# A decoder layer on one Trainium2 core: attention units regrouped to 4 heads x 512 queries, with other matrix work put between attention steps

## The chip, the core and the metric

One core of a Trainium2 chip runs the whole layer in one launch. The time is device time in microseconds (us), from the start of the program to its end. Engines: TensorE multiplies matrices (its results land in PSUM, eight banks of 128 partitions x 512 fp32 values), VectorE (DVE) and ScalarE (ACT) work elementwise and read PSUM, GpSimd (POOL) works on SBUF alone, and SP's queue issues DMAs. Each engine runs its instructions in order; they wait for each other through semaphores. TensorE's clock has two levels, 1.2 and 2.4 GHz; the profile gives the granted clock as a share of the higher.

## The reference

Two batches of 1024 tokens with 512 features go through a self-attention (16 query heads and 4 key-value heads of 32 features, no mask), a cross-attention (16 heads, 2048 context keys, masked) and a mixture of 8 experts with one expert per token. After each comes a residual sum and a layer norm.

```python
q, k, v = x @ wq.T + bq, x @ wk.T + bk, x @ wv.T + bv   # in heads
x = layernorm(x + softmax(q @ k.T * scale) @ v @ wo.T + bo)
scores = where(mask == 1, -1e9, Q @ K.T / sqrt(32))     # Q of x; K, V of the context
x = layernorm(x + softmax(scores) @ V @ Wo.T + bo)
probs = softmax(x @ router_w + router_b)
y = max(probs) * (x @ expert_w[argmax(probs)] + expert_b[argmax(probs)])
x = layernorm(x + y)
```

All inputs are fp32 but the mask, which is int32. In this data only one group of 256 keys per batch is not masked; the kernel finds it at run time, and has a branch for masks with more, which is not taken here, neither before nor after.

## The kernel before, in words

**Precision.** Queries and keys are stored in three parts of 32 rows (a high part, a low part, the high part again, or high, high, low), so that one product over 96 rows of type fp32r gives the scores. A 97th row subtracts the row's maximum: the queries carry the maximum there, the keys -1. Everything else is multiplied in fp32, which the trace records as two matmuls for one product.

**Front.** 24 jobs (4 blocks of 512 tokens, each with a key, a value and four query jobs) project x. ScalarE makes the high part of a key or query job (L633), VectorE the low part (L1165), SP stores each job in three DMAs (L218) to DRAM, from buffers for two jobs. Value jobs are stored too (L240).

**Self-attention.** A unit is one head with 1024 queries. Its queries, keys and values are loaded (L222 to L224). The row maxima come first: TensorE makes 16 tiles of 128 queries x 512 keys (`self_max`, L823), VectorE reduces each (L1134), TensorE turns the result (L816), ScalarE copies it (L623), and SP puts it into row 96 of the queries by a DMA (L230). This is done two units ahead. Then a loop over 8 chunks of 128 keys: two score tiles of 512 queries (L798), one exp of 1024 (L640), two products with the values (L809). The stationary operand of the product is 32 values and 32 ones, 64 columns; the two halves of the queries go to PSUM partitions 0 to 63 and 64 to 127 of one bank, so the sums over keys come out of the same product. TensorE's order is written out: scores of chunk c, products of chunk c-1, one max tile pair of the unit two ahead. The units run in loops of four. ScalarE copies a unit's result (L648) and GpSimd stores it (L536). Beside this GpSimd compares the mask with 1 (L551) and stores it, and VectorE looks for groups of keys not masked (L1176); GpSimd reduces their flags over partitions (L566). Context keys and values are projected between units 23 and 24.

**Between the attentions** (`out_stage`) sums and results are loaded again; VectorE inverts and scales them (L1117, L1286); TensorE makes the output projection (L956); GpSimd adds the bias to the residual (L580); VectorE adds, normalizes (L1262 to L1280), with the square root on ScalarE (L706); TensorE turns the rows (L922) and projects the queries of the cross-attention (L936), which are split and stored as in the front.

**Cross-attention.** 32 units of one head, 1024 queries and 256 keys. The mask comes into the scores by products with minus 2^100 times the identity, four of 128 columns to a score tile (L802), two of 256 to a max tile (L985, after the two of L982).

**Tail.** The second output stage with the router (L946), the choice of the expert for each token, a scatter of the tokens into tiles by expert (L601), 20 tiles of expert products (L1094), and a scatter to the output (L608).

```python
for c in range(QT + 1):                       # TensorE, L865 on, shortened
    scores(BANK_S + 2 * (c % 2), kst[:, g, :], g, c)
    weighted(vst[:, g, c - 1, :], (c - 1) % 2, c == 1, c == QT)
    self_max(u + 2, buf2, c)
```

## Time and profile before

| | |
|---|---|
| median of 3 runs | 1481.13 us (1477.61 to 1481.64) |
| the profiled execution: its span | 1477.3 us, 16756 instructions |
| TensorE busy | 1218.0 us (82%), mean granted clock 0.906 |
| VectorE, ScalarE, GpSimd busy | 638.7, 452.6, 234.1 us |
| share of the chain that ended last | TensorE 61%, DMA 18%, SP's queue 11%, ScalarE 3%, waiting for nothing shown 3%, VectorE 2%, GpSimd 1% |

The profiled execution's own time is not among the three runs; its span stands 3.8 us below their median. The stages, from the span's start: front to 202 us, self-attention to 625, context projection to 697, self-attention to 816, first output stage to 1034, cross-attention to 1227, second output stage to 1340, tail. The chain of waits follows the last instruction back, at each step to what released it. In a timeline, instructions that follow each other and are alike are merged: "x2" and the time from the first's start to the last's end; matmuls overlap, so the distance between starts tells the rate. In square brackets stands how long the engine was idle before and what ended it.

### The profile page before, as it was taken

How to read it: one execution, taken by the hardware profiler on the slowest of the kernel's cores; microseconds unless marked ns; L12 is line 12 of the kernel's file. 1: busy time of each engine (PE TensorE's matmuls, PEld its weight loads, DVE VectorE, ACT ScalarE, POOL GpSimd, SP SyncE). 2: the span in 40 equal slices, each digit the busy share in tenths (PEclk: the TensorE clock that was granted, in tenths of full speed). 3: DMA queues.
4: the chain of work that ended last, by engine and by line, in shares of the span. 5: the costliest groups of instructions: out<-in, count | busy, mean ns of one | idle time of the engine just before them, and what ended most of it. 6: DMA issues, size and time to landing. Idle time of an engine off the chain costs nothing.

```text
span 1477.3 us, 16756 instructions
## 1 busy us (share of the span) xinstructions
PE 1218.0 (82%) x4728; PEld 564.6 (38%) x4728; DVE 638.7 (43%) x1141; ACT 452.6 (31%) x594; POOL 234.1 (16%) x215
## 2 busy tenths in 40 slices
PE   8633869999999999966999787942998898892896
PEld 4211424444444434442443343411664564440442
DVE  0001447777777766513662343102443342552353
ACT  0000025455555454402545111100443344021111
POOL 4000003334444000000000211000000000333122
PEclk9875979999999999987999899975998999996898
DMA  7325335554553354334224464332444345647331
GB/s 247 112 96 139 100 114 154 167 160 150 160 166 121 100 180 161 87 85 115 86 64 121 119 161 158 123 128 91 132 129 128 105 129 158 160 132 271 105 111 57
DMA packets 150368, 195.07 MB, mean 132 GB/s; under 512 B 68870, under 2 KB 97158, under 8 KB 148258
## 3 DMA queue, kind: packets, MB, share of 16 engines
q1 hardware_dynamic: 136036, 137.61, 33.1%
q0 software_dynamic: 14272, 56.72, 10.5%
q8 instruction: 31, 0.51, 0.1%
q14 instruction: 29, 0.24, 0.1%
HBM read 116.05 MB, written 79.02 MB: 132 GB/s over the span
## 4 chain that ended last, share of the span: by engine, by line
PE 61%; DMA 18%; SPq 11%; ACT 3%; issue 3%; DVE 2%; POOL 1%; POOLq 0%; DVEq 0%; ACTq 0%
PE ps L809 20%; PE ps L823 9%; PE ps L798 9%; PE ps L956 6%; DMA q_sc<-lo 6%; SPq L218 5%; PE ps L1094 5%; DMA xq_sc<-lo 5%; ACT probs L640 2%; PE ps L982 2%; PE ps L985 2%; SPq L240 2%; PE ps L802 2%; DMA qst<-m_row 2%; DMA vst<-xv_sc 1%
## 5 line engine op out<-in xcount | busy, mean ns | idle before, releaser
L1134 DVE TENSOR_REDUCE m_part<-ps 128x1 f32<-128x512 f32 x512 | 329.6, 685 | 193.8 <-PE ps L823 193.1
L640 ACT ACTIVATE probs<-ps 128x1024 f32<-128x1024 f32 x320 | 323.9, 1021 | 235.5 <-PE ps L798 193.7
L809 PE MATMUL ps<-probs,vst 128*64 128x512 f32 x1280 | 340.6, 619 | 7.7 <-ACT probs L640 7.5
L798 PE MATMUL ps<-qst,kst 97*128 97x512 f32 x640 | 231.1, 427 | 42.3 <-DMA qst<-m_row 29.0
L823 PE MATMUL ps<-kst,qst 96*128 96x512 f32 x512 | 194.9, 461 | 21.9 <-DVE m_part L1134 21.2
L536 POOL DMA_DIRECT2D att_sc<-o_stage x64 | 35.0, 547 | 835.3 <-ACT o_stage L648 813.5
L823 PEld LDWEIGHTS ps<-kst,qst 96*128 96x128 f32 x512 | 82.4, 193 | 211.0 <-DVE m_part L1134 199.3
L798 PEld LDWEIGHTS ps<-qst,kst 97*128 97x128 f32 x640 | 120.0, 193 | 99.9 <-issue 52.5
L852 PE MATMUL ps<-xw 128*128 128x512 f32 x160 | 90.9, 719 | 53.9 <-DMA vst<-v_sc 26.6
L1345 DVE TENSOR_REDUCE m_slot<-ps 128x2 f32<-128x512 f32 x128 | 83.3, 686 | 117.1 <-PE ps L985 116.1
L809 PEld LDWEIGHTS ps<-probs,vst 128*64 128x64 f32 x1280 | 66.5, 136 | 129.9 <-issue 107.2
L982 PE MATMUL ps<-kst,qst 96*128 96x256 f32 x256 | 67.3, 350 | 36.1 <-issue 21.9
L551 POOL TENSOR_SCALAR big<-big 128x2048 bf16<-128x2048 int32 x16 | 86.1, 5379 | 14.4 <-DMA big<-mask_dram 9.2
L956 PE MATMUL ps<-xw,big 128*128 128x512 f32 x128 | 66.4, 680 | 22.5 <-DVE big L1262 22.5
L936 PE MATMUL ps<-xw 128*128 128x512 f32 x128 | 62.6, 645 | 16.5 <-DVE lo L1296 13.1
L1094 PE MATMUL ps<-xw,big 128*128 x160 | 73.7, 605 | 0.0
L852 PEld LDWEIGHTS ps<-xw 128*128 128x128 f32 x160 | 36.5, 234 | 96.2 <-issue 70.9
L956 PE MATMUL ps<-xw 128*128 128x512 f32 x128 | 59.8, 624 | 8.0 <-DVE xw L1286 8.0
L1165 DVE SCALAR_TENSOR_TENSOR lo<-ps,bq_s,hi 128x512 fp32r<-128x512 f32 x16 | 12.0, 751 | 121.3 <-ACT hi L633 121.3
L1296 DVE SCALAR_TENSOR_TENSOR lo<-ps,xbq_s,hi 128x512 fp32r<-128x512 f32 x16 | 12.0, 751 | 114.9 <-ACT hi L696 114.9
L623 ACT ACTIVATE m_row<-ps 8x128 fp32r<-8x128 f32 x64 | 17.0, 266 | 142.4 <-PE ps L816 131.6
L982 PEld LDWEIGHTS ps<-kst,qst 96*128 96x128 f32 x256 | 43.0, 211 | 42.6 <-issue 32.5
(154 smaller groups left out, 901.8 us busy)
## 6 DMA issues: line engine op xcount, KB each, us to landing
big<-mask_dram POOLq DMA_DIRECT2D x16, 1024.0 KB, 5.1
att_sc<-o_stage POOLq DMA_DIRECT2D x64, 256.0 KB, 4.3
qst<-q_sc SPq DMA_DIRECT2D x32, 384.0 KB, 3.7
kst<-k_sc SPq DMA_DIRECT2D x32, 384.0 KB, 4.7
qst<-xq_sc SPq DMA_DIRECT2D x32, 384.0 KB, 3.8
q_sc<-hi SPq DMA_DIRECT2D x32, 256.0 KB
mask_sc<-big POOLq DMA_DIRECT2D x16, 512.0 KB, 2.9
xq_sc<-hi SPq DMA_DIRECT2D x32, 256.0 KB
```

The costliest lines, as they stand in the source:

```text
L218: sp.dma_start(rows[c], src.bitcast(F32)).then_inc(done, 16)
L551: nc.gpsimd.tensor_scalar(mask_b[:, par, :], mask_i[:, par, :], 1.0, None, ALU.is_equal).then_inc(s["mask_eq"], 1)
L640: nc.scalar.activation(probs[:, c % 2, :].rearrange("p (a b) -> p a b", a=2), ps[:, BANK_S + 2 * (c % 2):BANK_S + 2 * (c % 2) + 2, :], ACT ...
L798: last = mm(ps[:, bank + half, :], st_buf[:, c * P:(c + 1) * P], qst[:, q_buf, cols], start=True, stop=True)
L809: last = mm(ps[64 * half:64 * half + 64, BANK_O, :], v_buf, probs[:, par, half * 512:half * 512 + 512], start=first, stop=stop, skip_group ...
L823: mm(ps[:, BANK_A + half, :], qst[0:96, buf, i * P:(i + 1) * P], kst[0:96, buf, half * 512:half * 512 + 512], start=True, stop=True).then_ ...
L852: last = mm(ps[:, bank, :], w, xt[:, k, t * 512:(t + 1) * 512], start=(k == 0), stop=(k == KC - 1))
L956: last = mm(ps[:, n % products, :], onum[a][t % 2][:, k, i * P:(i + 1) * P], w[:, k, :], start=(k == 0), stop=(k == KC - 1))
L982: mm(ps[:, bank, i * GK:(i + 1) * GK], qst[0:96, q_buf, (2 * f + i) * P:(2 * f + i + 1) * P], keys, start=(i == 0), stop=True, skip_group_ ...
L1094: mm(ps[:, n % 4, :], xsT[:, n % 2, k, :], xw[:, ds(expert * (KC * D) + k * D, D)], start=(k == 0), stop=True, skip_group_check=True)
L1134: nc.vector.reduce_max(m_part[:, k // 2, k % 2:k % 2 + 1], ps[:, BANK_A + k % 2, :], AX.X).then_inc(s["s_amax"], 1)
L1345: nc.vector.reduce_max(m_slot[:, 2 * f:2 * f + 2], ps[:, BANK_A + f % 2, :].rearrange("p (i k) -> p i k", i=2), AX.X)\
```

## The change

A unit is now 4 heads (that share keys and values in the self-attention) x 512 queries: 16 units of 8 steps and 16 units of 2 steps, 160 steps in all, all written out with no loops. In one step TensorE makes four max tiles for a step 10 ahead (3 ahead in the cross-attention), four score tiles in three banks, then the four products of the step before, and in every second step four products with ones for the sums over keys of two steps. The values' operand is now 32 columns, and the four heads write partitions 0, 32, 64 and 96 on of one bank. GpSimd adds the exps of two steps (128 x 512 at a time) so that the sums are made once for two.

The other matrix work stands in a table `FILL[s, w]`: w = 0 before the products of step s, w = 1 behind them; all of it shares one bank. So are placed: query jobs 3 to 15 (step 5 of a unit, behind the products), output projections of the self-attention (`WO`), turning their rows (`TR`), query jobs 16 to 31, context keys and values (`CK`, `CV`), turning the mask (`MT`), output projections of the cross-attention (`XWO`), their turning and the router (`TR1`, `RO`), and turning the maxima (`T`). Only 11 jobs stand ahead of the first step (`FRONT`), with ten groups of max tiles between them. Twelve jobs remain behind the last step (`LAST`). ScalarE, VectorE, GpSimd and SP walk through the same steps in the same order. Values stay in SBUF.

The sums of units 0 to 14 go to DRAM, come back over 128 partitions, are inverted, go to DRAM and come back spread over 32 partitions a head; from unit 15 on VectorE inverts them in place, in parts of 128 x 128. GpSimd multiplies (`scaled`), adds biases (`with_bias`) and normalizes (`norm`). The square root of the norms is `spread`, on ScalarE, for two rows at a time. The mask's flags are now made on ScalarE, two sums of 256 in each of the first 64 steps (`mask_sums`). The masked scores take one product of 512 columns with a mask turned beforehand. The zeros for the tail's tiles are stored at the start. The tail is unchanged but for the router, whose logits come out with tokens on partitions.

```diff
-            def weighted(v_buf, par, first, stop):
-                for half in range(2):
-                    last = mm(ps[64 * half:64 * half + 64, BANK_O, :], v_buf, probs[:, par, half * 512:half * 512 + 512],
-                              start=first, stop=stop, skip_group_check=True)
-                return last
...
+def group_at(s):
+    if s <= 117:
+        return s + 10
+    if 125 <= s <= 127 or s >= NSELF:
+        return s + 3 if s + 3 < NSTEP else None
+    return None
...
+FRONT = [("K", 0), ("Q", 0), ("K", 1), ("Q", 1), ("V", 0), ("V", 1), ("Q", 2), ("g", 0), ("g", 1), ("K", 2), ("g", 2), ("g", 3),
+         ("V", 2), ("g", 4), ("g", 5), ("K", 3), ("g", 6), ("g", 7), ("V", 3), ("T", 0), ("g", 8), ("g", 9)]
...
+    for v in range(3, 16):
+        put(v - 3, 5, 1, ("Q", v))
+    for t in range(3):
+        for i in range(4):
+            put(4 * t + 5, i, 0, ("WO", t, i))
+            put(4 * t + 5, 4 + i, 0, ("TR", t, i))
+        for i in range(4):
+            put(4 * t + 6, 1 + i, 0, ("Q", 16 + 4 * t + i))
...
+            def pair_sum(q, h):
+                pool.wait_ge(s["exp"], 4 * (2 * q + 1) + h + 1)
+                pool.wait_ge(s["pv"], 2 * q + 1)
+                nc.gpsimd.tensor_tensor(probs[slot(2 * q)][:, h, :], probs[slot(2 * q)][:, h, :], probs[1][:, h, :], ALU.add).then_inc(s["dadd"], 1)
...
+                if n == 66:
+                    pool.wait_ge(s["grp_ok"], 1)
+                    nc.gpsimd.partition_all_reduce(grp_r[:, :, :].rearrange("p b g -> p (b g)"),
+                                                   grp_m[:, :, :].rearrange("p b g -> p (b g)"), P, RMAX).then_inc(s["grp_all"], 1)
...
+            def spread(job):
+                r = residual(job)
+                act.wait_ge(s["o_ag"], r + 1)
+                if r >= 5:
+                    act.wait_ge(s["o_rs"], r // 2 - 1)
+                nc.scalar.activation(sd[:, r % 4 - 1:r % 4 + 1], mv[:, r % 4 - 1:r % 4 + 1, 1], ACT.Sqrt, bias=eps_s[:, 0:1]).then_inc(s["o_sd"], 1)
...
+            def exps(n):
+                for h in range(4):
+                    act.wait_ge(s["sc"], 4 * n + h + 1)
+                    if n % 2 and n >= 3:
+                        act.wait_ge(s["dadd"], 4 * ((n - 3) // 2) + h + 1)
+                        if h == 0:
+                            act.wait_ge(s["pv"], n - 1)
+                    if n % 2 == 0 and n >= 4 and h == 0:
+                        act.wait_ge(s["den"], (n - 4) // 2 + 1)
+                    nc.scalar.activation(probs[slot(n)][:, h, :], ps[:, (4 * n + h) % 3, :], ACT.Exp, scale=SCALE).then_inc(s["exp"], 1)
...
+            def mask_sums(n):
+                i, quarter = n // 4, n % 4
+                act.wait_ge(s[f"mi_in{n % 4}"], 16 * (n // 4 + 1))
+                for g in range(2):
+                    if n:
+                        act.wait_ge(s["m_scan"], 2 * n + g - 2)
+                    nc.scalar.activation(junk[(2 * n + g) % 3], mask_i[:, n % 4, g * GK:(g + 1) * GK], ACT.Square, bias=minus1[:, 0:1],
+                                         accum_out=grp[:, i, 2 * quarter + g:2 * quarter + g + 1]).then_inc(s["m_scan"], 1)
...
+            def score_tile(n, h):
+                u, c = STEPS[n]
+                k, t = u % 4, 4 * n + h
+                bank = t % 3
+                if t >= 3:
+                    pe.wait_ge(s["exp"], t - 2)
+                if u < 16:
+                    mm(ps[:, bank, :], kst[0:R + 1, k * S + c * P:k * S + (c + 1) * P], qst[0:R + 1, u % 3, h, :], start=True, stop=True)\
+                        .then_inc(s["sc"], 1)
...
+            def products(n):
+                u, c = STEPS[n]
+                if c == 0:
+                    pe.wait_ge(s["oev"], u) if u else pe.wait_ge(s["mi_free"], NF)
+                    if u == 16:
+                        pe.wait_ge(s["mi_free"], JOB["CV", 3] + 1)
+                pe.wait_ge(s["exp"], 4 * n + 4)
+                for h in range(4):
+                    if u < 16:
+                        v = vall[:, u // 8, c * P + u % 4 * DH:c * P + u % 4 * DH + DH]
+                    else:
+                        col = c * 512 + (u % 4 * 4 + h) * DH
+                        v = vall[:, 0 if u < 24 else 2, col:col + DH]
+                    last = mm(ps[h * DH:(h + 1) * DH, BANK_O, :], v, probs[slot(n)][:, h, :], start=(c == 0), stop=(c == chunks(u) - 1),
+                              skip_group_check=True)
+                last.then_inc(s["pv"], 1)
...
+            def sums(q):
+                u, c = STEPS[2 * q]
+                if c == 0 and u:
+                    pe.wait_ge(s["lev"], u)
+                pe.wait_ge(s["dadd"], 4 * q + 4)
+                for h in range(4):
+                    last = mm(ps[h * DH:(h + 1) * DH, BANK_L, :], ones[:, 0:DH], probs[slot(2 * q)][:, h, :], start=(c == 0),
+                              stop=(c == chunks(u) - 2), skip_group_check=True)
+                last.then_inc(s["den"], 1)
...
+                    for what, j in (("a", 0), ("s", 0), ("a", 1), ("s", 1), ("s", 2), ("a", 2), ("s", 3), ("a", 3)):
+                        if what == "s":
+                            score_tile(n, j)
+                        elif g is not None:
+                            max_tile(g, j)
+                for job in FILL[n, 0]:
+                    job_at(job)
+                if 1 <= n <= NSTEP:
+                    products(n - 1)
+                if n % 2 and 3 <= n <= NSTEP + 1:
+                    sums((n - 3) // 2)
+                for job in FILL[n, 1]:
+                    job_at(job)
+            pe.wait_ge(s["mi_free"], NL)
...
+                if u >= 1 and u - 1 <= 14 and n < NSELF + 8:
+                    w = u - 1
+                    if c == 2:
+                        sp.wait_ge(s["lev"], w + 1)
+                        sp.dma_start(den_sc[w, :].rearrange("(h t) -> h t", h=4), dn[0:P:DH, w % 2, :]).then_inc(s["dn_st"], 16)
+                        sp.wait_ge(s["dn_st"], 16 * w + 16)
+                        sp.dma_start(dcomp[:, :], den_sc[w, :].rearrange("(p t) -> p t", p=P)).then_inc(s["dc_ld"], 16)
+                    if c == 4:
+                        sp.wait_ge(s["rc"], w + 1)
+                        sp.dma_start(rec_sc[w, :].rearrange("(p t) -> p t", p=P), rcomp[:, :]).then_inc(s["rc_st"], 16)
+                        sp.wait_ge(s["rc_st"], 16 * w + 16)
+                        sp.wait_ge(*((s["att_ok"], w) if w else (s["f_ebd"], 32)))
+                        for h in range(4):
+                            sp.dma_start(bc[h * DH:(h + 1) * DH, :], rec_sc[w:w + 1, h * 512:(h + 1) * 512].broadcast_to([DH, 512])).then_inc(s["bc_ld"], 16)
...
+            def low(job):
+                kind, a = job
+                n, m = HEADNO[job], JOB[job]
+                dve.wait_ge(s["j_hi"], n + 1)
+                if n >= 2:
+                    dve.wait_ge(s[f"st{n % 2}"], stored(n - 2))
+                bias = bk_s[:, 0:1] if kind == "K" else xbk_s[:, a:a + 1] if kind == "CK" else (bq_s if a < 16 else xbq_s)[:, a % 4:a % 4 + 1]
+                nc.vector.scalar_tensor_tensor(out=lo[:, n % 2, :], in0=ps[:, job_bank(m), :], scalar=bias, in1=hi[:, n % 2, :].bitcast(F32),
+                                               op0=ALU.add, op1=ALU.subtract).then_inc(s["mi_free"], 1)
```

## Rows read from the trace of the kernel before

**Rows 1.** Stage table: stretch, its length, busy us per engine, clock, DMA share, GB/s.
```profile
core 0: us, PE busy (x) PEld busy (x) DVE busy (x) ACT busy (x) POOL busy (x), PEclk, DMA share, GB/s
0.00:202.40 202.40, 117.51 (x322) 59.33 (x322) 37.78 (x58) 15.17 (x22) 15.73 (x26) 0.79 0.42 135
202.40:625.50 423.10, 418.22 (x1561) 170.86 (x1561) 291.52 (x495) 212.38 (x240) 113.09 (x72) 1.00 0.47 146
...
816.00:1034.50 218.50, 142.52 (x353) 65.54 (x351) 56.66 (x106) 22.79 (x43) 20.96 (x17) 0.80 0.43 132
```
**Rows 2.** Chain of waits in the front: start us, us, what.
```profile
33.98 12.39 DMA q_sc<-lo
49.13 13.76 DMA q_sc<-lo
...
190.47 11.76 DMA qst<-m_row
```
**Rows 3.** DMA issues: count, KB each, median us to landing.
```profile
q_sc<-hi SPq DMA_DIRECT2D x32, 256.0 KB
...
xs_sc<-zeros POOLq DMA_DIRECT2D x8, 774.0 KB, 4.2
```
**Rows 4.** Timeline of TensorE, one self-attention chunk: start, us, line, operation, count.
```profile
347.32 0.63 PE L798 MATMUL ps<-qst,kst 97*128 97x512 f32 x2
347.80 0.28 PE L816 MATMUL ps<-ident,m_fin 128*8 128x128 f32 x1
348.00 1.08 PE L809 MATMUL ps<-probs,vst 128*64 128x512 f32 x4
349.01 0.73 PE L823 MATMUL ps<-kst,qst 96*128 96x512 f32 x2
...
350.12 0.65 PE L809 MATMUL ps<-probs,vst 128*64 128x512 f32 x2
```
**Rows 5.** Chain of waits from the cross-attention to the tail: start us, us, what.
```profile
1084.33 1.87 PE ps L809 x8
...
1145.21 1.84 DMA qst<-m_row
...
1287.45 6.87 PE ps L956 x16
...
1337.60 0.30 DVE lg L1376
```
**Rows 6.** Timeline of ScalarE and VectorE in the self-attention.
```profile
344.66 1.95 ACT L640 ACTIVATE probs<-ps 128x1024 f32<-128x1024 f32 x2
...
349.54 1.29 DVE L1134 TENSOR_REDUCE m_part<-ps 128x1 f32<-128x512 f32 x2 [0.37 <-PE ps L823]
```
**Rows 7.** Groups of instructions: count, busy us, mean ns of one, idle before.
```profile
L1165 DVE SCALAR_TENSOR_TENSOR lo<-ps,bq_s,hi 128x512 fp32r<-128x512 f32 x16 | 12.0, 751 | 121.3 <-ACT hi L633 121.3
...
L633 ACT ACTIVATE hi<-ps,bq_s 128x512 fp32r<-128x512 f32 x16 | 11.0, 687 | 145.3 <-DMA q_sc<-lo 85.8 <-DMA k_sc<-hi 44.3 <-PE ps L852 15.1
...
L1117 DVE RECIPROCAL den_s<-den_s 128x128 f32<-128x128 f32 x4 | 3.8, 948 | 0.0
...
L663 ACT ACTIVATE hi<-ps,xbk_s 128x256 fp32r<-128x256 f32 x8 | 3.5, 474 | 35.2 <-DMA xv_sc<-big 29.9 <-PE ps L889 5.3
...
L706 ACT ACT_TABLE_LOAD x2 | 2.6, 1283 | 0.0
```
**Rows 8.** GpSimd's adds: timeline, then their line (ns least/median/most, starts).
```profile
826.00 4.92 POOL L580 TENSOR_TENSOR big<-big,bo_s 128x512 f32<-128x512 f32 x4 [9.41 <-issue]
...
L580 POOL TENSOR_TENSOR big<-big,bo_s x16: 1250/1262/1823, 826.0 to 918.9; 128x512 f32<-128x512 f32 x16
L580 POOL TENSOR_TENSOR xw<-xw,bo_s x16: 1262/1268/1279, 1257.8 to 1316.2; 128x512 f32<-128x512 f32 x16
```
**Rows 9.** Timeline of TensorE in the cross-attention.
```profile
1092.34 0.48 PE L798 MATMUL ps<-qst,kst 97*128 97x512 f32 x1
...
1093.40 0.48 PE L982 MATMUL ps<-kst,qst 96*128 96x256 f32 x2
...
1093.87 0.48 PE L982 MATMUL ps<-kst,qst 96*128 96x256 f32 x2
```

More of the change, by code:

```diff
@@ L598, in _ @@
+            scaled(31)
+            for i in range(4):
+                with_bias(28 + i)
+            for i in range(4):
+                norm(28 + i)
+            pool.wait_ge(s["sc"], 4 * NSTEP)
+            nc.gpsimd.memset(eb_s.bitcast(F32), 0.0).then_inc(s["f_ebz"], 4)
             pool.wait_ge(s["f_zero"], 16 * 8)
@@ L1369, in per_expert @@
+            for part in range(4):
+                inverse(31, part)
+            for job in LAST:
+                if job[0] == "XWO":
+                    summed(job)
+                    if job[2] % 2:
+                        inverse_spread(job)
+                elif job[0] == "RO":
+                    logits(job)
             def per_expert(v):
```

1976 lines of the change are left out of this document (976 added, 1000 removed).

## The prediction

> **What bounds the kernel now.** I read the stage table first, then the chain of waits, then the timelines inside a stage. The profiled span is 1477.3 us, 3.8 below the median of the runs (1481.13); the sum below is made against the span and 3.8 is added at the end. No single engine bounds the whole. In the first 202 us TensorE works 117.5 us at a mean clock of 0.79, and between the two attentions (816 to 1034.5) 142.5 of 218.5 us at 0.80 [rows 1]: there the kernel waits for stores. Two jobs of the front are stored in 49.13 − 33.98 = 15.2 us, 7.6 us for the 768 KB of one job (three stores of 256 KB, [rows 3]), and the first row of maxima, issued behind such stores, lands after 11.76 us [rows 2]. In the self-attention TensorE is busy 418 of 423 us at clock 1.00 [rows 1]: TensorE's stream is the bound there, 2.12 us for one head, 1024 queries and 128 keys (348.00 to 350.12, [rows 4]). So the change can win in three places: the stores' waits, the products of the attention, and the clock.
>
> **Self-attention steps.** A new step is two old half-steps: four max tiles, four score tiles, four products. Two full tiles without a change of array shape are 0.48 us apart (347.32 to 347.80), so 0.24 each; four with the changes into and out of the column tiles take 1.11 (349.01 to 350.12), so the changes cost 0.15; two heads in two column groups take 1.01 (348.00 to 349.01) for four records [rows 4]. New: 8 × 0.24 + 0.15. The four heads now write four column groups of 32. No row shows four groups. Ends: side by side, 1.01; two at a time, 1.87, as eight records in two groups cost in the cross stage [rows 5]. I take 1.01, because in the timeline two groups lie wholly beside each other and nothing there limits the number to two; below 1.01 there is nothing, as two passes of 512 columns remain. The sums over keys, every second step, follow at once in the same shape: 1.87 − 1.01 = 0.86, upper end 1.72. Steps: 3.08 and 3.94, mean 3.51; 128 × 3.51 = 449. Max tiles have two banks, and a reduction takes 0.645 (1.29 for two, [rows 6]); the fourth tile of a step waits for the second reduction, about 0.2: 26. ScalarE stays under this: exps of 1024 follow each other at 0.97 [rows 6]; 256 elements cost 0.687 − 0.474 = 0.21 [rows 7], so 512 take about 0.97 − 0.43 = 0.54, 2.2 a step. In 64 steps two mask sums of 256 elements come to it, between 0.47 and 0.69 each [rows 7]: 3.1 to 3.6 of a step of 3.51 plus its jobs.
>
> **Other matrix work in self.** A projection or output job is four fp32 products, 6.87/2 = 3.44 us at full clock [rows 5]. 25 query, 12 output and 8 context jobs: 45 × 3.44 = 155. Transposes and mask turns (12, 16 and 8 small jobs, 0.25 to 0.86 by their columns): 18. None is hidden on TensorE; all of it took TensorE time before too, but there at 0.79 and 0.80 of the clock and between waits.
>
> **New waits, by place.** (1) 13 query jobs stand behind the products of step 5. Their high part (0.69) and low part (0.75) [rows 7] put VectorE in the low part while the next step's max tiles want reductions: 1.2 each, 16; the other 16 jobs stand before the products, 0.5 each, 8. (2) The row of maxima of the next unit is issued behind that job's stores (7.6 us) on the same queue: it lands some 11 us after step 6 began, where the next unit wants it after 9: 2 × 13 = 26, and 12 for the three units with four query jobs in a row. Lower end 0.5 a unit, upper end 11.8, the front's row [rows 2]. (3) Sums go to DRAM, come back, are inverted, go again. SP waits for each landing, VectorE for the second; while SP also waits for the mask sums, this reaches TensorE in seven units, about 1.1 each: 8. (4) The square root now stands between exps, so each of 16 pairs of rows pays two table loads of 1.283 [rows 7] on ScalarE, and waits for VectorE's statistics before it. Six fall here, some 2.5 us each of next step's scores held up: 15 (range 0 to 18). The Trainium skill, ScalarE: Activation LUTs, section Table sets: the hidden batching unit, says to batch calls by table set because exp to sqrt and back costs two loads of about 2.7 us. By it all 16 pairs would cost about 85 us of ScalarE instead of 41; the trace's 1.283 decides. (5) GpSimd's partition reduction stands between adds and changes its code twice; the first add after it in the old kernel came 9.41 us late with nothing to wait for [rows 8]: 2 × 9.4, less what slack there is, 18. Sum 16 + 8 + 26 + 12 + 8 + 15 + 18 = 103.
> GpSimd's adds: four in 4.92 us [rows 8]. After the products of an even step are done, 3.1 us into the odd one, they end at 8.4; TensorE wants them at 10.0. Hidden, with 1.6 us left; the longest add was 1.823 [rows 8], and four of these would end at 10.8.
> Self: 449 + 26 + 155 + 18 + 103 = **751**.
>
> **Front.** Only two key jobs and one query job have to be stored before the first max tile. First matrix work at about 7 us as now; three jobs' stores of 7.6 end near 45, and GpSimd's eight zero stores (774 KB each, [rows 3], formerly in the self stage) push them to about 52; loads to 57; but the row of unit 0 is issued behind four more jobs' stores and the reductions of ten groups, 57 + 4 × 7.6 = 88, row and issue 9: **97**, instead of 202 (190.47 + 11.76, [rows 2]). Range 80 to 120.
>
> **Cross.** Score tiles were 1.06/2 = 0.53, max pairs 0.47 [rows 9]. A unit of two steps: 8 × 0.53 + 8 × 0.47 + 0.30 + 2 × 1.01 + 0.86 + 0.25 = 11.4; the two old ones took 12.2. × 16 = 183. 20 jobs × 3.44 = 69; 28 small ones 24. The row of maxima, 1.84 from issue to landing [rows 5], is wanted at the next step: 1.0 × 16. Eight square roots 20. VectorE takes 5.2 for reductions and 4 × 0.948 for reciprocals [rows 7] a unit, under 11.4. Sum **312**.
>
> **Close and tail.** The last unit's adds 4.9, sums 1, copies 1, reciprocals 3.8, scale 1.3, then four jobs 13.8 and row norm, transposes and router 8, with some 5 at the half clock (1.2 GHz) after the gap: **39**. From the logits on nothing changes: 1477.3 − 1337.6 [rows 5] = **140**.
> Sum: 97 + 751 + 312 + 39 + 140 = 1339, with 3.8 **1343 us**, 9% below before.
>
> **Rivals.** *A, slower: the column groups go two at a time.* Each product group and each sum then costs 0.86 more: (160 + 80) × 0.86 = 206, of which some 30 replaces waits counted above: 1343 + 176 = 1519. It decides when 138 of these 176 come, that is when four groups lose over 78% of what they have over two. For: no row shows four. Against: two are fully side by side. Chance 0.12.
> *B: GpSimd becomes the bound.* Its adds run beside ScalarE's writes to the same buffers and VectorE's reductions all the time. At 1.823 a pair of steps is late by 0.8 us, 64 × 0.8 = 51: about 1394; at twice 1.23, 9.8 + 3.1 against 10.0, 2.9 late, 64 × 2.9 = 186: 1529. For: the one long add. Against: 31 others within 1.25 to 1.28. The Trainium skill, GPSIMD Engine Reference, section Engine selection, advises VectorE for elementwise work, GpSimd being about twice as slow with two inputs, and names a shared SBUF interface; the old rows show one such slow add, so it stays a rival. Chance 0.13.
> *C: SP's single order.* All loads, stores and waits for landings stand in one list, so one late landing delays the next row. At 9 us more in each of 13 units, 117: 1460. For: the front's row. Against: TensorE waited for no row in the old self stage, busy 418 of 423 us [rows 1]. Chance 0.13.
> *D: more overlap than I sum.* With half of the waits and the max wait gone and a front of 80: 1343 − 52 − 13 − 18 − 17 = 1243, at best 1190. Chance 0.12.
>
> **How the numbers follow.** The forecast has 0.50. The range 1210 to 1480 takes in C, B at its low price, most of D, the bounds of the front and of the rows; outside are A and B's upper end, and the best of D. 0.3% is about what a measurement can tell. Faster: forecast 0.50, D 0.12, C 0.11, B 0.09; same 0.02; slower 0.16 (A 0.12, rests of B and C).
>
> **What would show it.** In the profile after: eight product records starting within some 0.03 us of each other in fours, 1.0 us for a group; odd steps near 3.9; the add near 1.23; first score at 80 to 120; waits of TensorE for the row below 3 us; table loads of 1.283 some 32 times. A product group of 1.9, adds over 1.65, or the row's wait leading the list of waits would make it wrong.

## The result and the profile after

The kernel after takes 1454.95 us (four runs, 1452.99 to 1458.08) where the kernel before, run beside it, takes 1480.68: a ratio of 0.9843, 95% interval 0.9821 to 0.9865. It is faster by 1.6%, less than a fifth of the 9% forecast. The profiled span is 1451.2 us, 112 over the 1339 of the sum.

The page of the kernel after (busy time and share of each engine; the chain that ended last by engine and by line):

```profile
span 1451.2 us, 15321 instructions
PE 1157.4 (80%) x5000; PEld 553.7 (38%) x5000; DVE 628.0 (43%) x1092; ACT 559.1 (39%) x1161; POOL 606.7 (42%) x495
...
PE 52%; DMA 22%; DVE 7%; SPq 6%; issue 5%; ACT 4%; POOL 4%; POOLq 0%; DVEq 0%; ACTq 0%
DMA qst<-m_row 11%; PE ps L946 8%; PE ps L1072 8%; PE ps L987 7%; PE ps L965 6%; PE ps L1040 5%; PE ps L1200 5%; PE ps L997 3%; SPq L327 3%; DMA k_sc<-area 2%; DMA rec_sc<-rcomp 2%; DVE m_part L1226 2%; PE ps L951 2%; DMA qst<-q_sc 2%; POOL area L695 2%
```

The line to see is the first of the chain by line: the transfer of the row of maxima (qst<-m_row) is the largest single piece, 11% of the span; before, it had 2% of the chain, 11.76 us of that in the front [rows 2]. The stage table of the kernel after, cut where the first score, the first cross score, the last step's end and the last logits stand:

```profile
core 0: us, PE busy (x) PEld busy (x) DVE busy (x) ACT busy (x) POOL busy (x), PEclk, DMA share, GB/s
0.00:118.40 118.40, 70.73 (x227) 41.22 (x228) 34.83 (x56) 6.61 (x9) 13.44 (x33) 0.81 0.58 200
118.40:940.50 822.10, 685.41 (x3095) 314.93 (x3094) 367.55 (x617) 398.22 (x881) 384.88 (x302) 0.91 0.29 88
940.50:1265.00 324.50, 268.64 (x1261) 131.04 (x1260) 158.45 (x259) 127.14 (x214) 142.00 (x107) 0.94 0.30 86
1265.00:1316.70 51.70, 40.22 (x160) 24.31 (x158) 14.51 (x30) 9.50 (x15) 31.09 (x19) 0.71 0.01 3
1316.70:1451.20 134.50, 92.42 (x264) 42.19 (x264) 52.62 (x130) 17.63 (x42) 35.34 (x36) 0.84 0.37 126
```

| stage | forecast | measured | off by |
|---|---|---|---|
| front | 97 | 118.4 | +21 |
| self | 751 | 822.1 | +71 |
| cross | 312 | 324.5 | +12 |
| close | 39 | 51.7 | +13 |
| tail | 140 | 134.5 | -5 |

In the self stage TensorE idles for 822.1 - 685.4 = 137 us and its clock is 0.91; the first 423 us of the old one had 5 us idle and 1.00 [rows 1]. What it idles for stands in the waits of the whole run (who waited for whom, total, times, longest; the first line lies wholly in the self stage) and, for one unit boundary, in SP's and TensorE's timelines:

```profile
PE ps L946 <- DMA qst<-m_row: 90.1, 14, 14.4
ACT area L826 <- POOL area L695: 12.4, 7, 8.7
```
```profile
275.08 1.77 SPq L327 DMA_DIRECT2D q_sc<-area  x3
278.08 0.36 SPq L363 DMA_DIRECT2D area<-mask_dram  x1
278.48 0.81 SPq L356 DMA_DIRECT2D qst<-m_row  x1
286.63 0.35 SPq L344 DMA_DIRECT2D qst<-q_sc  x1
```
```profile
273.61 0.40 PE L965 MATMUL ps<-qst,kst 97*128 97x512 f32 x1
...
275.70 0.50 PE L946 MATMUL ps<-kst,qst 96*128 96x512 f32 x1 [0.99 <-DVE m_part L1226]
...
280.15 1.06 PE L987 MATMUL ps<-area,vall 128*32 128x512 f32 x8
281.03 1.04 PE L997 MATMUL ps<-area,ones 128*32 128x512 f32 x8
287.49 0.79 PE L946 MATMUL ps<-kst,qst 96*128 96x512 f32 x1 [5.42 <-DMA qst<-m_row]
288.08 0.63 PE L965 MATMUL ps<-qst,kst 97*128 97x512 f32 x1
...
291.20 1.90 PE L987 MATMUL ps<-area,vall 128*32 128x512 f32 x8
...
293.37 0.39 PE L965 MATMUL ps<-qst,kst 97*128 97x512 f32 x1
```

Step 6 of unit 3 begins at 273.61. The three stores of the query job are issued from 275.08 on, the row behind them at 278.48, and TensorE can go on at 287.49: 9.0 us for 8 KB. The trace has sixteen landings for this row: twelve come 2.9 to 3.4 us after its issue, the last four 8.0 to 9.0 us after it. Until shortly before, the stores are on the way: the load of these queries (L344), which waits for them, is issued at 286.63. TensorE has waited 5.42 us, and then runs slowly: step 0 of unit 4 lasts from 288.08 to 293.37, 5.29 us, and its product group 1.90 instead of 1.06. The small windows say why (same columns as the stage table):

```profile
275.80:281.60 5.80, 5.80 (x36) 2.37 (x36) 4.30 (x7) 4.72 (x14) 0.21 (x1) 1.00 0.36 101
281.60:287.40 5.80, 0.47 (x8) 0.00 (x0) 0.00 (x0) 0.04 (x1) 4.72 (x4) 0.89 0.36 129
287.49:293.03 5.54, 5.54 (x16) 2.68 (x16) 2.77 (x4) 3.26 (x8) 0.00 (x0) 0.51 0.60 142
293.03:300.50 7.47, 7.47 (x45) 3.33 (x41) 5.15 (x8) 6.77 (x17) 3.92 (x4) 1.00 0.22 70
```

After 5.8 us with 0.47 us of work the granted clock is 0.51, the lower level (1.2 GHz), for the next 5.5 us. So a late row is paid twice. Most plain units (those with one query job and no other jobs) take 41 to 45 us, the three with four query jobs in a row (6, 10 and 14) 67, 69 and 56.

### The profile page after: what moved, and what is told of

It is laid out like the page before. It is cut to its first block, busy times and chain, and to the rows that moved or that the text cites. A ratio compares the mean times of both kernels' runs of the same rounds, so it can differ in the third digit from the quotient of the medians.

```text
span 1451.2 us, 15321 instructions
## 1 busy us (share of the span) xinstructions
PE 1157.4 (80%) x5000; PEld 553.7 (38%) x5000; DVE 628.0 (43%) x1092; ACT 559.1 (39%) x1161; POOL 606.7 (42%) x495
## 4 chain that ended last, share of the span: by engine, by line
PE 52%; DMA 22%; DVE 7%; SPq 6%; issue 5%; ACT 4%; POOL 4%; POOLq 0%; DVEq 0%; ACTq 0%
DMA qst<-m_row 11%; PE ps L946 8%; PE ps L1072 8%; PE ps L987 7%; PE ps L965 6%; PE ps L1040 5%; PE ps L1200 5%; PE ps L997 3%; SPq L327 3%; DMA k_sc<-area 2%; DMA rec_sc<-rcomp 2%; DVE m_part L1226 2%; PE ps L951 2%; DMA qst<-q_sc 2%; POOL area L695 2%
## 5 line engine op out<-in xcount | busy, mean ns | idle before, releaser
L695 POOL TENSOR_TENSOR area<-area 128x512 f32<-128x512 f32 x320 | 397.5, 1274 | 511.6 <-PE ps L987 504.5
L826 ACT ACTIVATE area<-ps 128x512 f32<-128x512 f32 x640 | 342.5, 600 | 324.6 <-PE ps L965 243.3
L946 PE MATMUL ps<-kst,qst 96*128 96x512 f32 x512 | 261.7, 515 | 134.6 <-DMA qst<-m_row 90.1
L965 PE MATMUL ps<-qst,kst 97*128 97x512 f32 x512 | 200.6, 437 | 20.2 <-ACT area L826 11.5
L987 PE MATMUL ps<-area,vall 128*32 128x512 f32 x1280 | 183.0, 646 | 0.0
L1228 DVE TENSOR_REDUCE m_part<-ps 128x2 f32<-128x512 f32 x128 | 85.9, 681 | 77.7 <-PE ps L954 77.6
L951 PE MATMUL ps<-kst,qst 96*128 96x256 f32 x256 | 75.2, 377 | 38.9 <-DMA qst<-m_row 15.0
L997 PE MATMUL ps<-area,ones 128*32 128x512 f32 x640 | 88.5, 626 | 0.0
L1040 PE MATMUL ps<-xty,area 128*128 128x512 f32 x160 | 77.5, 630 | 9.4 <-POOL two_ones L663 8.5
L1200 PE MATMUL ps<-area,atta 128*128 x160 | 72.8, 598 | 0.1
L1072 PE MATMUL ps<-atta 128*128 128x512 f32 x128 | 64.5, 654 | 8.9 <-POOL atta L689 6.8
L852 ACT ACTIVATE pc<-area,minus 128x256 bf16<-128x256 int32 x128 | 64.4, 517 | 0.0
```

The source lines that it names most:

```text
L695: nc.gpsimd.tensor_tensor(probs[slot(2 * q)][:, h, :], probs[slot(2 * q)][:, h, :], probs[1][:, h, :], ALU.add).then_inc(s["dadd"], 1)
L826: nc.scalar.activation(probs[slot(n)][:, h, :], ps[:, (4 * n + h) % 3, :], ACT.Exp, scale=SCALE).then_inc(s["exp"], 1)
L946: last = mm(ps[:, bank, :], qst[0:R, u % 3, h, i * P:(i + 1) * P], kst[0:R, k * S + half * 512:k * S + half * 512 + 512], start=True, stop ...
L951: mm(ps[:, bank, i * GK:(i + 1) * GK], qst[0:R, u % 3, h, (2 * f + i) * P:(2 * f + i + 1) * P], kst[0:R, k * S + h * GK:k * S + (h + 1) * ...
L965: mm(ps[:, bank, :], kst[0:R + 1, k * S + c * P:k * S + (c + 1) * P], qst[0:R + 1, u % 3, h, :], start=True, stop=True)\
L987: last = mm(ps[h * DH:(h + 1) * DH, BANK_O, :], v, probs[slot(n)][:, h, :], start=(c == 0), stop=(c == chunks(u) - 1), skip_group_check=True)
```

## The experiments

Theory Q: the row lands late because it stands behind the query stores. Rivals: the row is slow by itself (L); what is moved comes back elsewhere (N). All runs are variants of the kernel after unless said; ratios are to the kernel before, run beside them. The table has the row's median time from issue to landing in the self stage (15 rows, 14 in best). One run, no_sqrt, is not in it: it leaves the square roots out, so only its stages can be compared. In the diffs, most semaphores and casts are left out.

| run | us | ratio, 95% interval | row lands after |
|---|---|---|---|
| kernel after | 1454.95 | 0.9843, 0.9821 to 0.9865 | 9.4 |
| q_late | 1408.06 | 0.9524, 0.9470 to 0.9578 | 2.8 |
| row_act | 1399.70 | 0.9462, 0.9409 to 0.9514 | 4.4 |
| lead | 1376.06 | 0.9299, 0.9237 to 0.9361 | 3.6 |
| q_rows | 1301.22 | 0.8790, 0.8743 to 0.8837 | 2.7 |
| loads3 | 1456.63 | 0.9862, 0.9818 to 0.9905 | 9.4 |
| heads_apart | 1359.01 | 0.9156, 0.9105 to 0.9207 | 2.7 |
| before_rows (kernel before) | 1345.92 | 0.9087, 0.9054 to 0.9120 | |
| q_rows + groups_pe | 1298.39 | 0.8759, 0.8724 to 0.8793 | |
| q_rows + zeros_only | 1289.51 | 0.8715, 0.8685 to 0.8744 | |
| q_rows + front_edits | 1279.03 | 0.8618, 0.8578 to 0.8658 | |
| best | 1248.86 | 0.8442, 0.8419 to 0.8464 | 2.6 |

### The order: q_late, row_act, lead

```diff
-        put(v - 3, 5, 1, ("Q", v))
+        put(v - 3, 7, 1, ("Q", v))
```

> Each Q job of a self unit goes from step 5 to step 7, so that SP issues the row of maxima (step 6) ahead of the three stores of Q and not behind them. Theory Q (the row lands late because it queues behind the three Q stores on SP's list): the row lands 2 to 3 us after its issue instead of 9, TensorE's 90 + 15 us of waits for qst<-m_row shrink to under 35, units of 42 to 44 us become 36 to 39, and the time is 1365 to 1395 us. Rival L (the row is slow by itself or through whatever else is in flight): it still lands 8 us or more after its issue and the time stays within 1440 to 1470. Rival N (what is moved comes back: now Q's load for the unit after next, or the round trip of the sums at steps 2 to 4, is behind the stores): the row is quick, but another wait of 4 us or more a unit takes its place and the time is 1410 to 1450.

The row lands after 2.8 us, so L falls: it is not slow by itself. But the time is 1408, between the figures for Q and for N. Rival N explains a part of what is missing: step 4 of the plain units from unit 1 on now lasts 6.8 to 11.3 us instead of 3.3 to 5.0. Another part is units 6, 10 and 14, whose rows still stand behind other stores (up to 10.2 us from issue to landing). The chain of waits in unit 3 of this run:

```profile
253.47 5.84 DMA den_sc<-dn
259.32 1.51 DMA dcomp<-den_sc
260.86 0.25 DVE rcomp L1404
261.11 0.56 DVE m_part L1226
```

The sums' way to DRAM takes 5.84 us where it took 2.08 (in the kernel after, 301.39), VectorE waits for it ahead of the next max tiles, and TensorE for those. Whatever follows the stores on the queue pays.

```diff
 # ScalarE, behind its copy of the maxima (row_of_maxima on SP for unit 0 alone)
+                    act.wait_ge(s["mi_free"], m + 1)
+                    act.dma_start(qst[96:97, job[1] % 3, :, :]..., m_row[:, :]...).then_inc(s["mrow"], 16)
```

> The transfer of each row of maxima after the first is issued by ScalarE, right behind its copy into m_row, and not by SP; the Q stores stay at step 5 on SP. This parts the two halves of theory Q. If it is SP's one list that holds the row back, the row lands 2 to 3 us after its issue, the waits for it fall under 35 us in total and the time is 1365 to 1395. If it is the DMA engines themselves, busy with the stores, the row on another queue still lands 6 to 9 us after its issue and the time is 1430 to 1460. Rival L (the row is slow by itself) gives the same 1430 to 1460, and the run with Q at step 7 tells these two apart.

It came out between the two: 1399.7, the row 4.4 us after its issue. Taken off SP's list the row overtakes the stores in part, but still shares something with them: in unit 1 twelve of its landings come 2.3 to 3.1 us after its issue and the last four 4.1 to 4.5. In that unit's chain:

```profile
187.01 4.52 DMA qst<-m_row
```

The Trainium skill, DMA: Bandwidth & Descriptors, section Queues, rings and completion order, says that each of the 16 DMA engines has a ring for each issuing queue and takes turns between them; the 4.4 us, between 9.4 in the stores' ring and 1.8 (the shortest row of every run), agree with that.

```diff
-    if s <= 117:
-        return s + 10
+    if s <= 116:
+        return s + 11
...   # and one more group of max tiles, ("g", 10), at the end of FRONT
```

> The groups of max tiles run 11 steps ahead of the scores instead of 10 (one more group before step 0), so that the row of maxima is transposed and issued at step 5, ahead of Q's stores, a whole step earlier. Theory Q: no step waits for a row in a plain unit (total under 15 us), units take 36 to 38 us, TensorE's clock stays near 0.97 or above in the self stage, and the time is 1350 to 1380 us. Rival L: the row lands 9 us after issue still, but issued 3.5 us earlier, so that some 45 us go and the time is 1400 to 1415. If the waits for the row are not what costs the time (the half clock after them has another cause), the waits go and the units stay above 40 us, 1430 or more.

1376, within theory Q's figures: plain units of 35 to 37.5 us, steps at unit starts of 3.31 (4.61 in unit 7, behind the late row of unit 6). The groups with several query jobs are not cured: the last steps of units 6, 10 and 14 take 8.2, 13.4 and 11.8 us, because there stores of several jobs stand ahead of the row all the same.

### The width of the stores: q_rows, loads3, heads_apart

```diff
-    sp.dma_start(q_sc[a * 4 * R:(a + 1) * 4 * R, :].rearrange("(h c d) t -> c h d t", c=3, d=DH)[c], src)
+    sp.dma_start(q_sc[a * 4 * R:(a + 1) * 4 * R, :].rearrange("(c p) t -> c p t", c=3)[c], src)
...
+    for c in range(3):
+        sp.dma_start(qst[c * DH:(c + 1) * DH, v % 3, :, :], q_sc[v * 4 * R:(v + 1) * 4 * R, :].rearrange("(c h d) t -> c d h t", c=3, d=DH)[c])
```

> Q's parts are stored as runs of 128 whole rows (the order of the rows in q_sc is part, head, dimension instead of head, part, dimension), and loaded by three transfers of 32 rows x 4 heads instead of one of 96. The branch that is not taken here would read the old order. If the stores are slow because each keeps only 4 of the 16 DMA engines busy, the three of a Q take 2.5 to 4 us and not 7.6, the row behind them lands 4 to 5.5 us after its issue, and the time is 1385 to 1420. If the width does not matter (256 KB each at whatever rate the queue has), the row stays at about 9 us and the time at 1445 to 1465.

Far beyond the expectation: 1301. The first three stages of this run, cut as above:

```profile
0.00:116.00 116.00, 70.44 (x226) 41.11 (x227) 34.93 (x56) 6.50 (x9) 13.44 (x33) 0.80 0.61 204
116.00:811.80 695.80, 656.85 (x3092) 300.43 (x3093) 365.39 (x617) 394.56 (x881) 385.70 (x302) 0.97 0.34 105
811.80:1119.20 307.40, 264.37 (x1239) 129.01 (x1258) 158.23 (x259) 127.00 (x214) 141.98 (x107) 0.96 0.33 91
```

The self stage loses 822.1 - 695.8 = 126 us. Of these 98 are idle time of TensorE (136.7 to 38.9) and 28 are the clock (busy 685.4 to 656.9 for the same work). Units 1 to 3 and 7 take 34.6 to 34.8 us, units 6 and 10 48.3. With the stores still ahead of it the row is there in time, so their order was never the root: their length was. From the first issue to the last landing the three stores take 11.5 us in the kernel after (275.08 to 286.62) and 3.7 here (213.73 to 217.45). Windows in which next to nothing else moves, first two of the kernel after, then one of this run, show why in the last two columns:

```profile
276.00:278.40 2.40, 2.40 (x14) 0.86 (x13) 1.56 (x4) 1.73 (x6) 0.00 (x0) 1.00 0.24 33
284.50:286.50 2.00, 0.00 (x0) 0.00 (x0) 0.00 (x0) 0.00 (x0) 1.82 (x2) 0.90 0.26 96
```
```profile
214.50:216.70 2.20, 2.20 (x13) 0.74 (x14) 1.68 (x3) 1.58 (x6) 0.00 (x0) 1.00 0.95 357
```

Three narrow stores together keep 0.24 to 0.26 of the 16 DMA engines busy, which is four, and after a slow start (33 GB/s) move 96 GB/s; the wide ones keep 0.95 busy and move 357 GB/s. The landings in the traces agree: twelve for the three narrow stores (280.54 to 286.62), four a store; 48 for the three wide ones (215.59 to 217.45), 16 a store. The row of the kernel after has 16 landings, and four of them are the late ones: only its pieces behind the stores on those four engines wait.

```diff
 # q_sc stored as in the kernel after
+    for c in range(3):
+        sp.dma_start(qst[c * DH:(c + 1) * DH, v % 3, :, :], q_sc[...].rearrange("(h c d) t -> c d h t", c=3, d=DH)[c])
```

> The other half of the edit that stored Q in rows, alone: q_sc keeps its old order and its three narrow stores, but each unit's queries are loaded by three transfers of 32 rows x 4 heads instead of one of 96 rows. If the width of the stores is what counts, nothing changes for the row: it lands some 9 us after its issue, plain units stay at 41 to 45 us and the time at 1440 to 1465. If the split of the loads was what helped, plain units fall to 35 to 38 and the time to 1310 to 1370.

1456.63, the row at 9.4: the split of the loads does nothing. It is the stores.

```diff
-    sp.dma_start(q_sc[a * 4 * R:(a + 1) * 4 * R, :].rearrange("(h c d) t -> c h d t", c=3, d=DH)[c], src)
+    for h in range(4):
+        row = a * 4 * R + h * R + c * DH
+        sp.dma_start(q_sc[row:row + DH, :], src[h * DH:(h + 1) * DH, :])
```

> On the kernel after as it is (1455 us): the same rows of q_sc, but each of Q's three stores is issued as four of 32 rows, one a head (12 transfers of 64 KB instead of 3 of 256 KB whose outermost dimension is 4 heads). This parts the shape of the transfer from the layout in DRAM, which the run with rows changed together. If a store is slow because the pieces of its outermost dimension, four, are all that is spread over the DMA engines, twelve stores of 32 pieces are as quick as rows of 128: the row lands 2 to 4 us after its issue (SP needs some 0.45 us for each of the nine further issues, which puts its own lag of 4 us in front of the row), last steps of plain units fall from 10 to 4.2 to 7, and the time is 1300 to 1350 us. If it was the layout (rows of four heads side by side), the row stays at 9 us or more and the time at 1440 to 1480.

The row lands after 2.7 us with the old layout in DRAM: it is the shape of the transfer. The twelve stores of unit 1 take 6.9 us from the first issue to the last landing (184.07 to 190.98). The time, 1359, is 9 over the expected range, and SP's timeline shows what it costs to issue twelve stores:

```profile
184.07 5.62 SPq L329 DMA_DIRECT2D q_sc<-area  x12
189.73 0.43 SPq L365 DMA_DIRECT2D area<-mask_dram  x1
190.21 0.52 SPq L358 DMA_DIRECT2D qst<-m_row  x1
```

The row is issued 6.1 us after the first store instead of 3.4, last steps of plain units take 6.2 to 7.8 us, and the first steps still pay the low clock (4.6 to 5.6 us).
The Trainium skill, DMA: Bandwidth & Descriptors, section Why a DMA increments its semaphore by 16 and not by 1, gives the rule: a transfer uses the largest number of engines up to 16 that divides the size of its slowest dimension on both sides. By it the old stores (slowest dimension 4 heads) use four engines, rows of 128 and pieces of 32 use 16; the shares of 0.24 and 0.95 and the row's 2.7 us in both runs agree.

### How much of it belongs to the change: before_rows

```diff
-    rows = dst[ds(head * R, 4 * R), cols].rearrange("(h c d) t -> c h d t", c=3, d=DH)
+    rows = dst[ds(head * R, 4 * R), cols].rearrange(*(("(h c d) t -> c h d t",) if keys else ("(c h d) t -> c (h d) t",)), c=3, d=DH)
```

> The kernel before, with the same edit as the run that stored Q in rows: Q's parts (self and cross) are stored as runs of 128 whole rows and loaded by three transfers of 32 rows. It asks how much of that edit's 154 us belongs to the change and how much to any kernel with these stores. If narrow stores held the kernel before back as much (its ScalarE waited 106.8 us for q_sc<-lo and 72.8 us for xq_sc<-lo), its front of 202 us and the 218 us between the attentions lose 40 to 90 us together, the self-attention stays at 423, and the time is 1390 to 1440 us. If before these stores were hidden or K's and V's narrow stores take their place, the time stays within 1455 to 1485 and nearly all of the 154 us is a cost that the new order of the work made.

The kernel before gains 135 us, more than expected, from the same edit. Its stages, cut at its first score, the last of the self-attention and the first of the cross-attention, and below them the last of these stretches in the kernel before as it was:

```profile
0.00:129.30 129.30, 101.53 (x322) 53.55 (x322) 36.71 (x56) 15.17 (x22) 15.73 (x26) 0.91 0.66 211
129.30:739.20 609.90, 579.56 (x2135) 240.98 (x2135) 364.96 (x615) 285.35 (x325) 120.49 (x84) 0.97 0.44 130
739.20:898.10 158.90, 133.00 (x364) 62.19 (x363) 56.35 (x106) 24.91 (x45) 21.11 (x17) 0.94 0.58 182
```
```profile
812.10:1034.40 222.30, 146.24 (x364) 66.56 (x362) 56.66 (x106) 24.99 (x45) 20.96 (x17) 0.80 0.43 130
```

The front falls from 202.4 to 129.3 us and the stretch between the attentions from 222.3 to 158.9; there the clock rises from 0.80 to 0.94. The self-attention stays as long as it was (609.7 and 609.9). The old kernel paid for the narrow stores in two stages of their own, the new one at nearly every unit boundary. With wide stores on both sides the change is worth 0.879/0.9087 = 0.967, 3.3%, against 1.6% with narrow ones.

### Other terms of the sum: no_sqrt, groups_pe

```diff
-    nc.scalar.activation(sd[...], mv[...], ACT.Sqrt, bias=eps_s[:, 0:1])
+    nc.scalar.activation(sd[...], mv[...], ACT.Identity, bias=eps_s[:, 0:1])
```

> On the kernel after with Q stored in rows (profiled span 1305.3, self stage 116.0 to 811.8, cross from there to 1112.9 at its last unit's first step). The square root of the norms after the two attentions is left out: ScalarE copies the variance with its bias instead, so that its 29 table loads of 1.283 us in these stages go and so does the switch between square root and exp; the norms' values and hence the router's choices differ, so only the stages up to the logits compare. If the forecast's two terms are right (15 us in self, 20 in cross), self falls to some 680 and cross to some 281, 35 us together. If the loads fall into slack of ScalarE, the two stages lose less than 8 us together.

```profile
116.50:802.60 686.10, 653.02 (x3096) 297.48 (x3094) 364.95 (x617) 378.85 (x869) 385.25 (x302) 0.98 0.35 106
802.60:1100.10 297.50, 261.31 (x1251) 127.32 (x1250) 155.96 (x257) 102.56 (x193) 134.18 (x101) 0.96 0.33 91
```

Self loses 695.8 - 686.1 = 9.7 us, cross up to its last step 301.1 - 297.5 = 3.6: between the two expectations. Of the 9.7, 5.3 stand where the square roots are (units 5, 9 and 13, 1.8 in each); most of the rest is in steps of unit 5 that vary among the runs without this edit too (its last step: 7.16 in q_rows, 5.07 in zeros_only). The table loads are there as forecast (15 and 14 times 1283 ns in the kernel after), but in the cross stage ScalarE is busy 127 of 324 us; that they fall into its idle time there is likely, not shown.

```diff
-    nc.gpsimd.partition_all_reduce(grp_r[...], grp_m[...], P, RMAX)
+    last = mm(ps[0:1, bank, 0:2 * (NG + 1)], ones[:, 0:1], grp_m[...], start=True, stop=True)   # TensorE, step 66
+    nc.vector.tensor_scalar(grp_r[0:1, :, :]..., ps[0:1, BANK_M, 0:2 * (NG + 1)], 0.5, None, ALU.is_gt)
```

> On the kernel after with Q stored in rows (1301 us). GpSimd's reduction over partitions of the mask flags at step 66 is replaced by one product with a column of ones on TensorE, and a comparison on VectorE; all else stays. If GpSimd's change of code there is what makes step 69 last 17.2 us and not 7.6, that step falls to 7.6 to 8.5 and the time to 1290 to 1294. If the step is long for another reason (the query job behind the products, the sums' round trip), it stays above 14 and the time at 1298 to 1304.

By the times it can't be told (the intervals overlap q_rows'). The profile shows the step: 10.64 us instead of 17.23, unit 8 37.6 instead of 44.2. So the reduction costs 6.6 us on the path, not the 18 of the forecast, though GpSimd's two pauses that wait for nothing shown are there: 5.78 us before it and 7.04 behind it in the kernel after (519.36 and 526.81). What is left over 7.6 is VectorE's: in the chain of groups_pe it works out the list of groups (L1310 to L1318, 452.82 to 455.01) before it reduces the next max tile, and the product group behind that takes 1.87 us.

### The front: front_edits, zeros_only

```diff
+    # K and context keys: "(c p) t -> c p t" as Q; loads by three
-    act.wait_ge(s["biasq"], 16 * 3)   # VectorE too; V's bias has its own semaphore, waited for at the first V
+    act.wait_ge(s["biasq"], 16 * 2)
-    for j in range(8): pool.dma_start(xs_sc[...], zeros...)
+    if n % 8 == 3 and n < 64: clear(n // 8)
```

> On the kernel after with Q stored in rows (1301 us, first score at 116.0 us). Three edits of the front: K's parts (and the context's keys) are stored and loaded in rows as Q's are; ScalarE's and VectorE's first parts wait for the two small biases and not for the broadcast one of V; GpSimd's eight zero stores of 774 KB go out one a unit from step 3 on. If the front is long by what its transfers wait for each other (SP's issues of 7.1 and 5.0 us at 21 and 29 us, ScalarE's 8 us of waiting for a store at 42), the first score comes at 80 to 95 us and the time is 1270 to 1285. If the ten groups of max tiles and the row behind four more jobs set it, the first score stays at 108 to 116 and the time at 1290 to 1302. If the zero stores only move their cost (they would then fall on Q's stores and rows), units 0 to 7 grow by 2 us or more each and the time stays near 1295.

The first score comes at 89.5 and the time is 1279, as the first theory had it; but units 1 to 4 grow by 2.6 to 3.2 us, so the third is right too: a zero store at step 3 falls on the sums' round trip.

```diff
 # of the three edits this one alone, at another step
+    if n % 8 == 0 and 8 <= n <= 64: clear(n // 8 - 1)
```

> On the kernel after with Q stored in rows (1301 us, first score at 116.0 us): of the three edits of the front only the zero stores' one, at the first step of units 1 to 8. The three edits together brought the first score from 116.0 to 89.5. The eight zero stores are 6.2 MB, at the 340 GB/s of the first slices of the page some 18 us of all DMA engines. If they are the larger part, the first score comes at 94 to 102 and the time is 1278 to 1290. If K's narrow stores and the wait for V's bias are, it stays at 108 to 116 and the time at 1293 to 1303.

```profile
0.00:104.60 104.60, 69.47 (x226) 39.61 (x227) 35.26 (x56) 6.60 (x9) 7.08 (x25) 0.82 0.53 166
```

The first score comes between the two, at 104.6: 11.4 of the 26.5 us; units 1 to 3 stay at 34.6. The other 15.1, by difference, belong to the keys' stores and the wait for V's bias together; these two were not parted.

### All together: best

```diff
-        put(v - 3, 5, 1, ("Q", v))
+        put(v - 3, 5, 0, ("Q", v))
 # with q_rows, the keys' rows and the bias of front_edits, zeros_only, groups_pe
```

> All that helped together, on the kernel after: Q's and K's parts stored and loaded in rows (the branch not taken reads the new order too), first parts not waiting for V's bias, the group flags by a product on TensorE, GpSimd's zero stores at the first step of units 1 to 8 (not the fourth, where units 1 to 4 grew by 2.7 to 3.3 us), and each plain query job ahead of the products of step 5 and not behind them, where the step after it lasted 4.56 us and not 3.31. Against 1279 us: 4 units x 3 = 12, some 6 for the flags, 13 x 1.2 = 15 for the query jobs: 1240 to 1255 us. If the zero stores fall on the queries' loads or the row there, and the job ahead of the products only moves the wait (scores of the next step), it stays at 1265 to 1280.

1248.86, ratio 0.8442: faster than both kernels and than the old one with wide stores. Plain units are 33.5 to 33.7 us, step 6 is 3.48 instead of 4.56, as the job ahead of the products costs 3.44 and nothing else. The self stage, in the stage table of this run:

```profile
89.00:756.50 667.50, 651.20 (x3097) 297.63 (x3096) 366.28 (x618) 393.25 (x881) 391.77 (x309) 0.98 0.39 119
```

TensorE is busy for 651 of 667.5 us at a clock of 0.98: now it is the bound, as the forecast's sum along TensorE had taken it to be in the kernel after.

## Why the prediction was right and wrong

**Right: the steps.** Four column groups run side by side: eight product records take 1.06 us and eight of the sums 1.04 (above), where four records in two groups took 1.08 [rows 4], so rival A falls. Rival D's 1243 was not reached by overlap that came of itself; only the edits of the last run get there. Where no row is late, steps last 3.31 and 4.17 us (q_rows) against 3.08 and 3.94 plus 0.2 for the max wait; a query job 3.44. Without its two terms for the row the forecast's self stage is 751 - 38 = 713, and q_rows measures 695.8; the square roots and the reduction, priced too high (below), come to about the difference.

**Right: GpSimd is not the bound.** One line of the groups of the kernel after, with the waits above:

```profile
L695 POOL TENSOR_TENSOR area<-area 128x512 f32<-128x512 f32 x320 | 397.5, 1274 | 511.6 <-PE ps L987 504.5 <-issue 7.0
```

The 320 adds take 1.274 us on average, and ScalarE waited for them 12.4 us in all: rival B falls.

**Wrong, the step that failed: new waits, place (2).** "it lands some 11 us after step 6 began, where the next unit wants it after 9: 2 × 13 = 26, and 12 for the three units with four query jobs in a row." That the row would stand behind the stores was right; what that costs was not. At the boundary shown it lands 13.9 us after step 6 began (273.61 to 287.49) and was wanted after 8.5: 5.4, not 2. The forecast's 11 took the stores at 7.6 us; they take 11.5 from the first issue to the last landing, and the row's last pieces come behind them. The 7.6 was the distance between the stores of one job and the next in the front; from a store's issue to its landing, with another job's stores on the way, the same rows had 12.39 and 13.76 [rows 2]. How the 11.5 divides between the slow start and the loads of the mask on the same queue was not tried. A second part of the cost is missing altogether: the step behind a late row runs at the low clock and takes 4.7 to 5.6 us in plain units instead of 3.3. And the four query jobs in a row cost units 6, 10 and 14 together 19.0 + 20.6 + 13.0 = 53 us by q_rows, not 12. Against the two terms of 38 stand the 126 us that the wide stores take off this stage: 28 of them are the clock and 98 idle time of TensorE, and its waits for the row account for 88 of these (98.9 us in this stage of the kernel after, 10.4 in q_rows).

This is rival C's mechanism, which was given 0.13. Its size was another (9 us in each of 13 units; measured are 6 to 9 in a plain unit and 53 in three others), and that its 1460 stands so near the 1455 is partly luck: the self stage is 71 over the forecast, and the front, cross and close add 47, of which the tail takes 5 back. The evidence held against C did not bear on it: TensorE waited for no row in the old self stage because no query was stored in that stage. The front's row, 11.76 us behind such stores [rows 2], was the row that was nearest, and stood in the forecast as an upper end alone.

**Wrong, upstream of it: a duration taken as given.** The forecast read 7.6 us for 768 KB, 103 GB/s, from [rows 2, 3] and moved it about. That whole stretches average 132 to 146 GB/s, with gaps in them [rows 1], should have made it ask why these stores are so slow; the answer, four DMA engines, is worth 154 us here and 135 in the kernel before.

**Front, +21.** The sum let the zero stores cost 7 us and the rest follow the stores; zeros_only gives them 11.4, and the keys' narrow stores and V's bias 15.1 more.

**Cross, +12.** The last query jobs are stored in this stage: with wide stores it takes 307.4 us, 17 less, and lies under the forecast's 312 (in which the square roots are 16 too high).

**Close, +13.** The forecast had 8 us for row norm, transposes and router. In the chain from 1265 on the router has 11.3 us (L1082), GpSimd's norm 6.2 (L677, 2.08 us for a tile) and the transposes 5.1 (L1079), 22.6 together, at a clock of 0.71 in this stage.

**Too high:** the square roots (35 forecast, 13.3 at most by no_sqrt) and GpSimd's reduction (18, 6.6). They hid a part of the error: without them the sum would have stood lower still.

**Sign and range** held: faster, and 1454.95 within 1210 to 1480.

## What to carry to other kernels

When a change moves stores from a stage of their own into a tight loop, list for each queue what is issued behind them and who waits for that; here an 8 KB row paid for the 768 KB ahead of it. Before a transfer's duration is carried over, divide its bytes by its time: a rate well below its neighbours' is a fault to mend (here transfers whose outermost dimension was 4), not a price. And ask whether the duration is the distance between two transfers or the time from issue to landing (7.6 and 11.5 us here): who waits, waits for the landing. A stall of TensorE can cost more than its length: behind the 5.42 us above, the next step took 2 us more at the low clock, while behind 0.99 us (before the max tile at 275.70) the clock stayed at 1.00.

## What the runs showed of the hardware

- A row of 8 KB lands 1.8 us after its issue with no store on the way (844.99 in the kernel after), and 9.4 (median) behind three stores of 256 KB whose outermost dimension is 4, though twelve of its sixteen landings have come after some 3 us; behind the same bytes with 128 or 32 there, 2.7. From ScalarE's queue, with the narrow stores in SP's, 4.4.
- After 5.8 us with 0.47 us of matrix work the granted clock was 0.51 for 5.5 us, then 1.00 again.
- On GpSimd a tensor_scalar with two per-partition operands over 128 x 512 fp32 takes 2.08 us, a sum of two such tiles 1.27:

```profile
L677 POOL TENSOR_SCALAR xres<-xres,mv,rs 128x512 f32<-128x512 f32 x16 | 33.2, 2084 | 0.2
```

- ScalarE's sum along a row is two instructions, 517 ns for 256 elements and 210 to read the sum:

```profile
L852 ACT ACTIVATE pc<-area,minus 128x256 bf16<-128x256 int32 x128 | 64.4, 517 | 0.0
...
L852 ACT ACTIVATION_READ_ACCUMULATOR pc<-area,minus 128x1 f32 x128 | 26.9, 210 | 0.0
```
